# Expert rows scattered to places that travel with them, loaded and summed plainly; weights without padding; one filler product per tile

## The chip, the cores and the metric

The kernel runs on one core of one Trainium2 chip. The metric is the device time of one execution in microseconds; the median of several runs is compared. A profiled execution gives the rows quoted here, and its times are counted from the start of its span.

## The reference

The program is one block of a network. Input x is 4 sequences of 512 tokens with 256 channels.

```
h = layernorm(x) * (1 + ca) + sa;   x = x + ga * attn(h)        # state-space attention, inner width 4096
h = layernorm(x) * (1 + cb) + sb;   x = x + gb * ffn(h)
ffn(h):
  probs = softmax(h @ gate_w.T)                                  # 64 experts
  w, idx = top_k(probs, 6);  w = w / sum(w)
  routed[t] = sum over the 6 experts e of t: w[t,e] * (silu(h[t] @ w1[e].T) @ w2[e].T)    # 256 -> 176 -> 256
  shared = (silu(g) * u) @ shared_down.T,  g, u = split(h @ shared_gate_up.T)              # inner width 352
  return routed + shared
```

All is float32. 2048 tokens with 6 experts each make 12288 pairs of a token and an expert.

## The kernel before

The attention comes first and lasts to about 1110 us. Products in float32 are made of three products each: both factors are split into a high part, which TensorE takes at its faster float32 format, and the rest (`high` on ACT, `low` on DVE or POOL), and `split_mm` adds hi×hi, hi×lo and lo×hi (lines 367 to 369). Loops run on the engines themselves (`Fori`).

While the attention runs, SP also writes zeros over the whole DRAM buffer `grouped` (`fill_zeros`, 64 transfers of 320 KB).

**Routing.** DVE picks six experts per token, and PE and DVE count. Every expert's pairs get whole tiles of 128 rows in `grouped`; there are at most 96 + 64 = 160 tiles (`ETILES`), and that many are always computed. `rows6[token, k]` is the row of a pair, `owner_no[tile]` the expert of a tile. Both are ready at about 1197 us.

**Sends.** `send` on POOL, for each of 16 token tiles: copy h into a send buffer (L1350), add the row numbers into `row_at` (L1338), one small add so that they are written (`pass_by`, L1334), then six indirect DMAs of 128 rows of 1 KB to `grouped` (L1356). Beside it PE, ACT and DVE compute the shared expert, and DVE then works out each pair's weight `share6` with 18 operations (L1211 to L1216).

**Expert loop.** 160 tiles, four per turn of the loop. POOL loads two tiles of rows at a time (`load_rows`, L1368). SP's `load` reads two owners from SBUF into registers (L333), waits until the buffer of the tile four before is free (L335, L336) and loads an expert's w1 and w2 as one block of 128 × 864 columns (L337, 432 KB; w2 has 88 rows and is padded to 128). `store` writes two tiles of results to `outputs` (L342, 256 KB). PE turns the rows (L623), makes the first product for tile i (12 matmuls of 128 columns), the second one for tile i − 1 (6 matmuls of 256 columns), and two filler products (`fill(2)`, L655), whose result nobody reads. ACT makes the high parts and silu, POOL the low part of w1 (L1283 `take`), DVE the other low parts and the copy of the result into `y_rows` (L1231). Before the loop PE runs 24 fillers.

**Gather.** For each token tile POOL again adds the row numbers and starts six indirect DMAs that fetch the rows of the six pairs from `outputs` (L1399). DVE multiplies them by the shares and adds (L1265, L1269), PE turns the sum (L688), DVE adds it into `x_all` (L1274), and SP stores each sequence when it is done (L357).

The order on each engine is the order of the code; there is no scheduler. Each engine waits on semaphores. SP, POOL and ACT start DMAs in that order too, so a wait on a queue holds what stands behind it.

## Time and profile before

| | us |
|---|---|
| median of 3 runs | 1912.36 (1911.58 to 1915.92) |
| profiled execution, time | 1900.93 |
| its span | 1898.9 |
| granted TensorE clock, mean | 0.889 of full |

| engine | busy us | share |
|---|---|---|
| PE | 1525.1 | 80% |
| DVE | 1271.4 | 67% |
| ACT | 928.8 | 49% |
| POOL | 839.1 | 44% |

The profiled execution is 11.4 us faster than the median, so a difference worked out on it is applied to the median. The page has the span in 40 slices of 47.5 us:

```
PE   6689998799996899999986999740599999999000
DVE  3568886588886688875888855460266666666344
ACT  3465554555554655546555533210377777777000
POOL 0343442434433443434334400687555555554676
PEclk9799999899998999998999985875799999999555
DMA  4012221022220122210222200222499999998333
```

Slices 24 to 28 (counted from 1) are the routing and the sends, 29 to 37 the expert loop, 38 to 40 the gather. SP has no row of its own: its instructions are DMA issues, waits and register work, which are not counted as busy, so its load has to be read from the instructions of its lines.

### The profile page before, as it was taken

What the parts mean: (1) busy time and instruction counts of PE and PEld (TensorE: products, weight loads), DVE (VectorE), ACT (ScalarE), POOL (GpSimd) and SP (SyncE); (2) the same over time, 40 slices, a digit from 0 to 9 for tenths busy, and PEclk for the clock granted to TensorE, in tenths of its full rate; (3) what the DMA queues carried; (4) which work ended last, traced back from release to release, by engine and by line L of the source; (5) the groups of instructions that cost most, each with busy time, mean ns of one, the idle gap of its engine ahead of it and who ended that gap; (6) DMA issues with size and microseconds to landing.
All of it is one profiled execution on the core that took longest, in us unless ns stands there. A gap on an engine that the chain in (4) does not pass through costs nothing. (4 is left out here: it accounts for less than half of the span.)

```text
span 1898.9 us, 35408 instructions
## 1 busy us (share of the span) xinstructions
PE 1525.1 (80%) x9480; PEld 1154.6 (61%) x9480; DVE 1271.4 (67%) x2089; ACT 928.8 (49%) x1696; POOL 839.1 (44%) x810
## 2 busy tenths in 40 slices
PE   6689998799996899986999978740599999999000
PEld 5466665566664666655666648530488988888000
DVE  3568886588886688875888855460266666666344
ACT  3465554555554655546555533210377777777000
POOL 0343442434433443434334400687555555554676
PEclk9799999899998999998999985875799999999555
DMA  4012221022220122210222200222499999998333
GB/s 136 1 56 94 88 91 47 8 94 86 94 84 10 49 92 94 88 53 0 94 94 83 84 10 1 99 78 91 124 283 279 291 283 282 285 284 252 107 112 102
DMA packets 110563, 217.46 MB, mean 115 GB/s; under 512 B 14160, under 2 KB 51536, under 8 KB 110416
## 3 DMA queue, kind: packets, MB, share of 16 engines
q1 hardware_dynamic: 94928, 171.07, 28.7%
q0 software_dynamic: 15616, 46.15, 7.4%
q8 instruction: 9, 0.15, 0.0%
q14 instruction: 10, 0.08, 0.0%
HBM read 160.55 MB, written 56.62 MB: 114 GB/s over the span
## 5 line engine op out<-in xcount | busy, mean ns | idle before, releaser
L1296 POOL TENSOR_TENSOR ssq<-ssq,ysq 128x512 f32<-128x512 f32 x128 | 164.4, 1285 | 463.9 <-ACT ysq L752 463.9
L965 DVE SCALAR_TENSOR_TENSOR e<-bank,scal,e 128x511 f32<-128x511 f32 (+2 forms) x384 | 287.1, 748 | 56.6 <-ACT e L747 19.2
L367 PE MATMUL bank<-h_hi,wi_hi 128*128 x512 | 238.6, 466 | 19.1 <-POOL wi_lo L1283 14.5
L442 PE MATMUL bank<-e,wn 128*128 128x512 f32 x512 | 252.8, 617 | 0.0
L1283 POOL TENSOR_TENSOR ew_lo<-ew,ew_hi 128x352 fp32r<-128x352 f32 x160 | 153.6, 960 | 186.9 <-ACT ew_hi L698 186.8
L369 PE MATMUL bank<-h_hi,wi_lo 128*128 x512 | 206.1, 403 | 0.0
L368 PE MATMUL bank<-h_lo,wi_hi 128*128 x512 | 202.3, 395 | 0.0
L747 ACT ACTIVATE e<-bank,scal 128x512 f32<-128x512 f32 x128 | 99.6, 778 | 195.7 <-PE bank L369 195.7
L1283 POOL TENSOR_TENSOR wi_lo<-wi,wi_hi 128x512 fp32r<-128x512 f32 x128 | 165.1, 1290 | 53.2 <-ACT wi_hi L698 53.2
L655 PE MATMUL bank<-h_hi,consts_r 128*128 128x512 f32 x344 | 107.9, 400 | 95.5 <-DMA x_rows<-grouped 95.5
L367 PE MATMUL bank<-hw_hi,ew_hi 128*88 128x128 f32 x640 | 159.6, 254 | 0.3 <-POOL ew_lo L1283 0.3
L759 ACT ACTIVATE e<-e 128x512 f32<-128x512 f32 x128 | 80.8, 631 | 159.0 <-DVE e L965 158.8
L1000 DVE TENSOR_TENSOR m<-el,gmask 128x1024 f32<-128x1024 f32 x128 | 156.3, 1221 | 0.1
L368 PE MATMUL bank<-hw_lo,ew_hi 128*88 128x128 f32 x640 | 151.6, 242 | 0.0
L369 PE MATMUL bank<-hw_hi,ew_lo 128*88 128x128 f32 x640 | 151.5, 242 | 0.0
L367 PEld LDWEIGHTS bank<-h_hi,wi_hi 128*128 128x128 f32 x512 | 97.9, 191 | 87.3 <-issue 70.4
L698 ACT ACTIVATE ew_hi<-ew 128x864 fp32r<-128x864 f32 x160 | 146.2, 914 | 3.5 <-DMA ew<-expert_w 3.4
L878 DVE TENSOR_TENSOR hid_lo_rows<-hid_rows,hid_hi_rows 88x256 fp32r<-88x256 f32 x160 | 67.9, 425 | 119.4 <-ACT hid_hi_rows L698 119.4
L436 PE MATMUL bank<-m,xt 128*64 128x128 f32 x2048 | 140.1, 279 | 6.9 <-DVE xt L1006 6.8
L436 PEld LDWEIGHTS bank<-m,xt 128*64 128x64 f32 x2048 | 109.2, 136 | 53.1 <-issue 42.1
L442 PEld LDWEIGHTS bank<-e,wn 128*128 128x128 f32 x512 | 87.0, 189 | 84.5 <-issue 82.5
L1315 POOL TENSOR_TENSOR mov_lo<-at_lo,consts 128x1024 fp32r<-128x1024 f32 x32 | 83.9, 2625 | 108.1 <-DVE mov_hi L977 108.1
(239 smaller groups left out, 3809.7 us busy)
## 6 DMA issues: line engine op xcount, KB each, us to landing
ew<-expert_w SPq DMA_DIRECT2D x160, 432.0 KB, 4.7
wi<-in_w SPq DMA_DIRECT2D x128, 256.0 KB, 2.6
grouped<-zeros_out SPq DMA_DIRECT2D x64, 320.0 KB, 2.7
x_rows<-grouped POOLq DMA_DIRECT2D x80, 256.0 KB, 5.3
outputs<-y_rows SPq DMA_DIRECT2D x80, 256.0 KB, 5.2
wo<-out_w SPq DMA_DIRECT2D x128, 128.0 KB, 2.3
x_all<-x_t SPq DMA_DIRECT2D x4, 512.0 KB, 8.6
out_t<-x_all SPq DMA_DIRECT2D x4, 512.0 KB, 3.5
```

What stands on the lines that cost most here:

```text
L367: mm(out, w_hi, x_hi, start=first, stop=False)
L368: mm(out, w_hi, x_lo, start=False, stop=False)
L369: return mm(out, w_lo, x_hi, start=False, stop=last)
L436: i = mm(p_y[head, t * P:(t + 1) * P], xt[:, t, head], m[:, t, hd, :], start=True, stop=True)
L442: i = mm(p_out[k][:, :], wn[:, par, k * P:(k + 1) * P], y[:, par, :], start=do_out == "first", stop=do_out == "last")
L655: mm(bank[6][:, :], ident_r, h_hi[:, 0, 0:SEQ], start=True, stop=True)
L698: return f(dst, src, ACT.Identity)
L747: f(acc[:, par, :], p_hid[:, :], ACT.Identity, bias=col(TAP_AT + TAPS), scale=col(TAP_AT + TAPS - 1)).then_inc(S["tap0"], 1)
L965: v.scalar_tensor_tensor(dst[:, d:], src[:, 0:SEQ - d], taps(TAPS - 1 - d), dst[:, d:], ALU.mult, ALU.add).then_inc(S[done], 1)
L1000: v.tensor_tensor(m[:, :, :, :].rearrange("p t h (r l) -> p (t h) r l", l=CHUNK), e[:, :, None, :].broadcast_to([P, TILES * 2, CPT, CHUNK] ...
L1283: return g_.tensor_tensor(dst, src, hi.bitcast(F32), ALU.subtract)
L1296: g_.tensor_tensor(ssq[:, :], ssq[:, :], ysq[:, :], ALU.add).then_inc(S["ssq_done"], 1)
```

## The change

`grouped` changes its form. Each expert has a fixed region of 2176 rows (`REGION`), and one more region of 128 rows (`SPARE`) holds zeros. A row has 260 columns: 256 of h and four that hold the pair's own number, token × 6 + k, as an integer. A row without a pair holds the number `NOWHERE`. Rows past an expert's count have to be zeros, so SP writes 128 rows of zeros behind each expert's last pair, once the counts are known (64 transfers of 133 KB with 64 value loads); `fill_zeros` in the attention is gone.

DVE writes the sent rows with their numbers (`send_rows`: a copy of 128 × 6 × 256 and one of 128 × 6 × 4), into four buffers; four token tiles before the share weights, then one after each unit of the shared expert. POOL only starts the 96 indirect DMAs. The send buffers share their SBUF with `x_rows` and `ew`, so no weights can be loaded before the last row has been sent; DVE then clears the part of `ew` that the shorter w2 doesn't fill.

In the expert loop SP loads, for every tile alone, w1 (128 × 352), w2 (88 × 2 × 256) and the rows (128 × 260), with a value load for the owner and one for the tile's first row. The loops are unrolled into straight code. POOL writes each result with an indirect DMA to the row of `outputs` whose number lies in `x_rows`' column 256; numbers past the end are skipped. PE makes one filler per tile. The outputs of a token then stand together, and the gather is 16 plain loads of 768 KB on SP (`got`, four buffers).

```diff
-ZERO_COLS = EROWS * EMB // (BATCH * PAIRS // 2 * P)
+ROW = EMB + 4
+REGION = TOKENS + P
+SPARE = EXPERTS * REGION
+XD, YD, GD, HD = 12, 6, 4, 4
+NOWHERE = 1 << 20
...
+            with ExitStack() as early:
+                h_send = sb("h_send", [P, HD, TOP_K, ROW], on=early)
+            with ExitStack() as late:
+                got = sb("got", [P, GD, TOP_K, EMB], on=late)
+            x_rows = sb("x_rows", [P, XD, ROW], on=part)
             ew = sb("ew", [P, DEEP, ECOLS], on=part)
...
 SP
-                    fill_zeros(b, jj)
...
-            def load(n, h):
-                i_ = DEEP * n + 2 * h
-                owners = [sp.value_load(owner_no[0:1, bass.ds(i_ + c, 1)], min_val=0, max_val=EXPERTS - 1) for c in range(2)]
-                for c, e in enumerate(owners):
-                    sp.wait_ge(S["w_lo"], START["w_lo"] + i_ + c - 3)
-                    sp.wait_ge(S["w2_lo"], START["w2_lo"] + i_ + c - 3)
-                    sp.dma_start(ew[:, 2 * h + c, :], expert_w[bass.ds(e, 1), :, :].rearrange("a p n -> p (a n)"))\
-                        .then_inc(S[f"w_in{2 * h + c}"], 16)
-            def store(n, h):
-                sp.wait_ge(S["row_done"], START["row_done"] + DEEP * n + 2 * h + 2)
-                sp.dma_start(tile_pair(outputs, n, h), y_rows[:, 2 * h:2 * h + 2, :]).then_inc(S[f"row_out{h}"], 16)
...
+            def load_weights(i):
+                e = sp.value_load(owner_no[0:1, i:i + 1], min_val=0, max_val=EXPERTS - 1)
+                sp.wait_ge(S["w_lo"], START["w_lo"] + i - 3)
+                sp.wait_ge(S["w2_lo"], START["w2_lo"] + i - 3)
+                sp.dma_start(ew[:, i % DEEP, 0:W1_COLS], expert_w1[bass.ds(e, 1), :, :].rearrange("a p n -> p (a n)"))\
+                    .then_inc(S[f"w_in{i % DEEP}"], 16)
+                sp.dma_start(ew[0:IHALF, i % DEEP, W1_COLS:ECOLS].rearrange("p (h n) -> p h n", h=2),
+                             expert_w2[bass.ds(e, 1), :, :, :].rearrange("a h p n -> p (a h) n"))\
+                    .then_inc(S[f"w_in{i % DEEP}"], 16)
+            def load_rows(i):
+                row = sp.value_load(first_row[0:1, i:i + 1], min_val=0, max_val=SPARE)
+                if i >= XD:
+                    j = i - XD
+                    sp.wait_ge(row_out[j % YD], 16 * (j // YD + 1))
+                sp.dma_start(x_rows[:, i % XD, :], grouped_rows[bass.ds(row, P), :]).then_inc(x_in[i % XD], 16)
+            sp.wait_ge(S["fill_rows"], 1)
+            for e in range(EXPERTS):
+                row = sp.value_load(fill_row[0:1, e:e + 1], min_val=0, max_val=SPARE - P)
+                sp.dma_start(grouped_rows[bass.ds(row, P), :], zeros_out[:, :]).then_inc(S["xs_zero"], 16)
+            sp.wait_ge(S["owners"], 2)
+            sp.wait_ge(S["xs_zero"], 16 * (EXPERTS + 1))
+            for q in range(HD):
+                sp.wait_ge(S[f"sent{q}"], 16 * TOP_K * GTILES // HD)
+            sp.wait_ge(S["zeros_set"], 3)
+            for i in range(DEEP + 2):
+                load_rows(i)
+                if i < DEEP:
+                    load_weights(i)
+            for i in range(DEEP, ETILES):
+                load_weights(i)
+                if i + 2 < ETILES:
+                    load_rows(i + 2)
+            for j in range(ETILES - YD, ETILES):
+                sp.wait_ge(row_out[j % YD], 16 * (j // YD + 1))
+            for g in range(GTILES):
+                if g >= GD:
+                    sp.wait_ge(S["acc_chain"], START["acc_chain"] + TOP_K * (g - GD + 1))
+                sp.dma_start(got[:, g % GD, :, :], outputs[g * P * TOP_K:(g + 1) * P * TOP_K, :]
+                             .rearrange("(p k) n -> p k n", k=TOP_K)).then_inc(S[f"got{g % GD}"], 16)
...
 PE
-                fill(2)
+                fill(1)
...
 DVE
+            def send_rows(g):
+                dve.wait_ge(S["h_copied"], g // TILES + 1)
+                if g >= HD:
+                    dve.wait_ge(S[f"sent{g % HD}"], 16 * TOP_K * (g // HD))
+                v.tensor_copy(h_send[:, g % HD, :, 0:EMB], ht[:, g:g + 1, :].broadcast_to([P, TOP_K, EMB])).then_inc(S["h_ready"], 1)
+                v.tensor_copy(h_send[:, g % HD, :, EMB:ROW].bitcast(U32),
+                              dest_no[:, g, :, None].broadcast_to([P, TOP_K, ROW - EMB])).then_inc(S["h_ready"], 1)
...
+            for q in range(HD):
+                dve.wait_ge(S[f"sent{q}"], 16 * TOP_K * GTILES // HD)
+            v.memset(ew[P // 2:P, :, W1_COLS:ECOLS], 0.0).then_inc(S["zeros_set"], 1)
...
 POOL
+            def scatter(i):
+                pool.wait_ge(S["row_done"], START["row_done"] + i + 1)
+                g_.indirect_dma_start(outputs, bass.IndirectOffsetOnAxis(x_rows[:, i % XD, EMB:EMB + 1].bitcast(U32), 0),
+                                      y_rows[:, i % YD, :], None, bounds_check=TOKENS * TOP_K - 1, oob_is_err=False)\
+                    .then_inc(row_out[i % YD], 16)
+            for i in range(ETILES):
+                first_weights(i)
+                if i >= 3:
+                    scatter(i - 3)
```

How instructions move, at three places. SP's queue in the expert loop, before; one half turn, which serves two tiles (`ISA` are register and check instructions, TENSOR_LOAD is the value load):

```order
L342 DMA outputs<-y_rows 128x2x256
L333 ISA
L333 TENSOR_LOAD owner_no
L333 ISA x3
L333 TENSOR_LOAD owner_no
L333 ISA x2
L337 ISA
L337 DMA ew<-expert_w 128x864
L335 REGISTER_ALU
L337 ISA
L337 DMA ew<-expert_w 128x864
```

After, SP's queue for one tile:

```order
L336 TENSOR_LOAD owner_no
L336 ISA x2
L339 ISA
L339 DMA ew<-expert_w 128x352
L341 DMA ew<-expert_w 88x2x256
L347 TENSOR_LOAD first_row
L347 ISA x2
L351 ISA
L351 DMA x_rows<-grouped 128x260
```

SP has two value loads and three transfers for one tile, where it had two value loads and three transfers for two.

POOL in the expert loop, before (two tiles):

```order
L1368 DMA x_rows<-grouped 128x2x256
L1371 REGISTER_ALU
L1283 TENSOR_TENSOR ew_lo<-ew,ew_hi 128x352
L1371 REGISTER_ALU
L1283 TENSOR_TENSOR ew_lo<-ew,ew_hi 128x352
```

POOL after, from the last send into the loop (`hsw` is the buffer that `y_rows` lies in):

```order
L1354 DMA grouped<-h_send,rows 139392x260 x96
L1301 TENSOR_TENSOR ew_lo<-ew,ew_hi 128x352 x4
L1365 DMA outputs<-hsw,x_rows 12288x256
L1301 TENSOR_TENSOR ew_lo<-ew,ew_hi 128x352
L1365 DMA outputs<-hsw,x_rows 12288x256
```

The load of rows has left POOL for SP, and an indirect store per tile has come to POOL from SP's plain one.

The gather, before, on POOL:

```order
L1338 ISA
L1338 TENSOR_TENSOR row_at<-rows,no 128x6
L1396 ISA
L1334 TENSOR_TENSOR passing<-no 128x1
L1399 DMA ht<-outputs,row_at 128x256 x6
```

After, on SP, behind its last loads of weights:

```order
L339 DMA ew<-expert_w 128x352
L341 DMA ew<-expert_w 88x2x256
L376 DMA got<-outputs 128x1536 x16
L380 DMA out_t<-x_all 256x1x512 x4
L79 UNCONDITIONAL_BRANCH
```

96 indirect loads on POOL have become 16 plain ones on SP.

## Rows read from the trace of the kernel before

**Rows 1.** stretches: length, busy us of PE, PEld, DVE, ACT, POOL, clock, DMA share, GB/s
```profile
1110.00:1197.00 87.00, 67.94 (x288) 56.40 (x288) 45.06 (x133) 25.98 (x38) 0.03 (x1) 0.60 0.00 1
1197.00:1352.00 155.00, 54.08 (x217) 41.54 (x218) 48.98 (x55) 16.83 (x26) 122.35 (x147) 0.68 0.27 96
1360.00:1756.00 396.00, 388.04 (x3508) 352.76 (x3509) 271.59 (x636) 305.48 (x636) 204.06 (x237) 1.00 0.90 278
```

**Rows 2.** timeline of PE in the loop: start, length in us, engine, line, tiles
```profile
1502.19 0.30 PE L367 MATMUL bank<-hw_hi,ew_hi 128*88 128x128 f32 x1
...
1503.96 0.63 PE L655 MATMUL bank<-h_hi,consts_r 128*128 128x512 f32 x2
...
1504.56 0.30 PE L367 MATMUL bank<-hw_hi,ew_hi 128*88 128x128 f32 x1
```

**Rows 3.** SP's queue, waits from 1380 to 1740 us: total us, times, longest
```profile
SPq L336 <- DVE ew_lo L878: 80.2, 72, 1.9
```

**Rows 4.** SP's queue, line 333, ns min/median/max, first and last start
```profile
L333 SPq FUSED_REGOPS  x312: 37/152/179, 1197.6 to 1744.2; - x156
L333 SPq TENSOR_LOAD <-owner_no x160: 263/284/1117, 1197.1 to 1743.2; - x160
```

**Rows 5.** SP's queue, line 337, ns min/median/max
```profile
L337 SPq DMA_DIRECT2D ew<-expert_w x160: 332/333/351, 1198.6 to 1746.2; - x160
```

**Rows 6.** SP's queue, line 342, ns min/median/max
```profile
L342 SPq DMA_DIRECT2D outputs<-y_rows x80: 372/407/676, 1368.4 to 1758.5; - x80
```

**Rows 7.** timeline, first loads and first send: start, length in us
```profile
1196.97 1.79 POOL L1350 TENSOR_TENSOR x_rows<-ht,consts 128x256 f32<-128x256 f32 x1 [91.92 <-DVE rows L1175]
...
1198.64 0.93 SPq L337 DMA_DIRECT2D ew<-expert_w  x2
...
1200.36 1.64 POOL L1356 DMA_INDIRECT grouped<-x_rows,row_at  x1 [1.18 <-issue]
```

**Rows 8.** instruction groups of the loop: count | busy us, mean ns | idle before
```profile
L1283 POOL TENSOR_TENSOR ew_lo<-ew,ew_hi 128x352 fp32r<-128x352 f32 x159 | 152.7, 960 | 186.8 <-ACT ew_hi L698 186.8
```

**Rows 9.** DMA packets, MB, share of 16 engines, 1348 to 1352 us (x_rows)
```profile
q0 software_dynamic: 158, 0.52, 45.0%
```

**Rows 10.** the same, 1756 to 1762 us (y_rows stores)
```profile
q1 hardware_dynamic: 544, 0.52, 26.0%
```

**Rows 11.** the same, 1197 to 1205 us (ew loads)
```profile
q1 hardware_dynamic: 490, 1.53, 58.1%
```

**Rows 12.** timeline of POOL, one token tile of the sends
```profile
1286.98 1.01 POOL L1356 DMA_INDIRECT grouped<-x_rows,row_at  x1
1288.30 0.96 POOL L1356 DMA_INDIRECT grouped<-x_rows,row_at  x1 [0.31 <-issue]
...
1295.64 1.01 POOL L1356 DMA_INDIRECT grouped<-x_rows,row_at  x1
```

**Rows 13.** DVE, the only wide memset (128x640)
```profile
2.04 0.59 DVE L882 MEMSET zeros_out<- 128x640 f32 x1
```

**Rows 14.** DVE, one of the three groups of the share sums, 1230 to 1290 us
```profile
L1214 DVE TENSOR_TENSOR pos<-pos,shares 128x1024 f32<-128x1024 f32 x6 | 7.8, 1292 | 0.2
```

**Rows 15.** timeline, the last send and the first load of rows
```profile
1345.27 0.96 POOL L1356 DMA_INDIRECT grouped<-x_rows,row_at  x1 [0.30 <-issue]
1348.30 1.51 POOL L1368 DMA_DIRECT2D x_rows<-grouped  x2 [2.06 <-issue]
```

**Rows 16.** timeline, end of the loop and the second token tile gathered
```profile
1758.05 0.42 DVE L1231 COPY y_rows<-bank 128x256 f32<-128x256 f32 x1 [0.80 <-PE bank L369]
...
1761.06 0.20 POOL L1338 TENSOR_TENSOR row_at<-rows,no 128x6 uint32<-128x6 uint32 x1 [7.05 <-DMA outputs<-y_rows]
...
1779.08 0.35 DVE L1265 TENSOR_SCALAR ht<-ht,share 128x256 f32<-128x256 f32 x1 [2.73 <-DMA ht<-outputs,row_at]
...
1783.48 0.61 DVE L1274 SCALAR_TENSOR_TENSOR x_all<-bank,mod,x_all 128x128 f32 x2 [0.89 <-PE bank L688]
```

**Rows 17.** timeline, the last sum
```profile
1894.74 0.61 DVE L1274 SCALAR_TENSOR_TENSOR x_all<-bank,mod,x_all 128x128 f32 x2 [0.90 <-PE bank L688]
```

More of the change, by code:

```diff
@@ L340, in store @@
-            def store(n, h):
-                sp.wait_ge(S["row_done"], START["row_done"] + DEEP * n + 2 * h + 2)
-                sp.dma_start(tile_pair(outputs, n, h), y_rows[:, 2 * h:2 * h + 2, :]).then_inc(S[f"row_out{h}"], 16)
-            sp.wait_ge(S["owners"], 1)
-            for n in range(2):
-                for h in range(2):
-                    load(n, h)
-            with sp.Fori(1, ETILES // DEEP - 1) as n:
-                for h in range(2):
-                    store(n - 1, h)
-                    load(n + 1, h)
@@ L352, in _ @@
-            for n in (ETILES // DEEP - 2, ETILES // DEEP - 1):
-                for h in range(2):
-                    store(n, h)
+            def load_weights(i):
[7 more added lines that the diff above has]
+                    .then_inc(S[f"w_in{i % DEEP}"], 16)
@@ L862, in _, with weights @@
-            weights(0, 0)
-            rows_in(0, 0)
-            rows_in(0, 1)
-            with act.Fori(0, ETILES // DEEP - 1) as n:
-                for r in range(DEEP):
-                    step(n, r)
-            for r in range(DEEP):
-                step(ETILES // DEEP - 1, r, ahead1=r < DEEP - 1, ahead=r < DEEP - 2)
+            def weights(i):
+                act.wait_ge(S[f"w_in{i % DEEP}"], 32 * (i // DEEP + 1))
+                act.wait_ge(S["second_mm"], START["second_mm"] + i - 3)
+                high(ew_hi[:, i % DEEP, :], ew[:, i % DEEP, :]).then_inc(S["w_hi"], 1)
@@ L1243, in _ @@
-            rows_in(0, 0)
-            rows_in(0, 1)
-            second_weights(0, 0)
-            for r in range(DEEP):
-                step(0, r, before_it=r > 0)
-            with dve.Fori(1, ETILES // DEEP - 1) as n:
-                for r in range(DEEP):
-                    step(n, r)
-            for r in range(DEEP):
-                step(ETILES // DEEP - 1, r, ahead=r < DEEP - 1, ahead2=r < DEEP - 2)
-            row_out(ETILES // DEEP - 1, DEEP - 1)
-            dve.wait_ge(S["share_chain"], 3 * TOP_K)
@@ L1404 @@
+            for i in range(ETILES - 3, ETILES):
+                scatter(i)
 def kernel(L0_attn_input_states, L0_attn_mask, L0_attn_W_in, L0_attn_conv_w, L0_attn_conv_b, L0_attn_dt_bias,
```

381 lines of the change are left out of this document (169 added, 212 removed).

## The prediction

> **What bounds the kernel now.** I read the table of stretches first [rows 1], because the busy shares of the whole span mix stages with different limits. The attention, up to about 1110 us, keeps its instructions; only SP's fill of `grouped` leaves it, and nobody there waits for that. Four places remain.
>
> The expert loop, 1360 to 1756 us, is PE's: 388.0 of 396 us busy, at a full clock [rows 1]. One tile takes 1504.56 − 1502.19 = 2.37 us where it runs undisturbed [rows 2], and 397.5 / 160 = 2.48 on average. The DMA engines are 90% busy beside it. SP looks idle and is not: in 360 us and 145 tiles its queue waits 80.2 us [rows 3], so it is occupied 280 / 145 = 1.93 us per tile. Keep this number; the change lands on it.
>
> The sends before the loop are POOL's: 8.66 us per token tile, 1.26 from one indirect DMA to the next [rows 12], with 122 of 155 us busy [rows 1]. The gather behind the loop is POOL's again: 7.05 us of idling for the last store, then the sum of a token tile closes every 7.9 us and DVE sits 2.73 us before each [rows 16].
>
> **Sends.** The copy of h, the row numbers and the extra add leave POOL, so 8.66 falls to 6 × 1.264 = 7.58 us per token tile, or 121 for 16. Before, the stretch runs from 1200.36 [rows 7] to 1345.27 + 0.96 = 1346.2 [rows 15]: 145.9. DVE now makes the sent rows. Its copy of 6 × 256 columns costs at most 6 × 0.42 = 2.5 us (the row copy, 256 columns, [rows 16]) against a need every 7.58, so it keeps up while it is not waiting for the shared expert's chain. I allow 4 us for the places where it is: 125.5 (121 to 135), **−20.4**. The routing chain gains some seven DVE operations of 0.15 to 0.3 us, but POOL no longer starts with a copy of 1.79 us and the 1.18 behind it [rows 7]; I take the start as unchanged (−1 to +3). SP's 64 zero fills cost 64 × (0.57 + 0.57) = 73 us (prices below) and lie beside the sends. The 18 share operations (1.29 us each [rows 14], 23 us in all) stand behind the last copy, which is made about 30 us before the last send ends, since four buffers run ahead; they stay covered.
>
> **Hand-over.** Weights are no longer loaded ahead, because the send buffers lie over them. After the last send's issue come 2.4 us of landing (estimate from the 2.06 idle plus the issue in [rows 15]) and the memset of 2048 columns: 640 cost 0.59 [rows 13], so 1.8. SP's first load goes out at 1200.36 + 125.5 + 2.4 + 1.8 = 1330.1. Before, it took 11.7 us from the first load of rows (1348.30 [rows 15]) to the loop (1360), so PE begins near 1341.8.
>
> **The loop: SP.** Before, SP carries for two tiles two value loads, two weight loads and one store. After, for every tile: a value load, the load of w1, the load of w2, another value load, the load of rows. Prices:
> - value load: TENSOR_LOAD 0.284, FUSED_REGOPS 0.152 [rows 4] and a check, with the gaps 0.57. The first two take from 1197.1 [rows 4] to about 1198.4, 1.3 together with a slow first one; that is the upper bound, 0.65.
> - DMA with an address from a register: 0.93 us for two until the second ends, each 0.34 long, so 0.93 − 0.34 = 0.58 from one to the next [rows 5, 7].
> - w2 shares w1's register, so 0.49, between the bare 0.33 [rows 5] and the 0.58; its 176 rows lie between 128 and the 256 that cost 0.407 [rows 6]. The load of rows 0.52.
>
> Sum 0.57 + 0.57 + 0.49 + 0.57 + 0.52 = **2.72 us per tile**, over PE's 2.37 and over all others: PE without one filler 2.37 − 0.22 = 2.15 (two fillers and the transposes lie between 1503.96 and 1504.56, [rows 2]); POOL 0.96 [rows 8] plus an indirect DMA of 0.96 + 0.30 [rows 12] plus a little, 2.3. So SP becomes the bound; the removed filler and the smaller weights buy nothing. All loads: 160 × 2.72 = 435.2, until 1765.3. From the last load to the last row copy: landing, split, two products, copy, about 10.2. The last copy ends at 1775.5 instead of 1758.05 + 0.42 = 1758.5 [rows 16]: **+17.0**.
>
> The DMA engines: a y_rows row of 1024 B costs 0.26 × 16 × 6 / 544 = 46 ns, a 3456 B weight row 0.581 × 16 × 8 / 490 = 152, the x_rows packets 0.45 × 16 × 4 / 158 = 182 [rows 9 to 11]. After, one tile has 128 rows of 1408 B, 176 of 1024, 128 of 1040 and up to 128 scattered: 26 to 31 engine-us, 1.6 to 2.0 us over 16 engines, against 0.90 × 2.48 = 2.2 before. Not the bound. The trace has no transfer of 88 partitions. The Trainium skill ("DMA: Bandwidth & Descriptors", section "Why a DMA increments its semaphore by 16 and not by 1") says a transfer uses the largest count up to 16 that divides its slowest dimension, which makes 11 engines of 88 rows. By that rule the busiest engine would need 2.2 to 2.4 us per tile: still under 2.72, so it moves case C below, not this sum.
>
> **Gather.** Loads are plain and POOL has none of it. Behind the last row copy: the last scatter 3.7 (a store landed in 1761.06 − 1758.47 = 2.6, plus an issue of 1.0), the first load of 768 KB 4.4 (the two x_rows loads, 256 KB each, took 3.3), then DVE alone: from TENSOR_SCALAR at 1779.08 to 1783.48 + 0.61 [rows 16] are 5.0 us, 5.07 with the step to the next, × 16 = 81.1. Together 89.2, where the kernel before needs 1894.74 + 0.61 − 1758.47 = 136.9 [rows 16, 17]: **−47.7**. The load of 768 KB per 5.07 us is 155 GB/s, under the loop's 278 [rows 1]. The store of the result is unchanged.
>
> **Sum.** +17.0 − 47.7 = −30.7 (the −20.4 is inside the 17.0, since it moves SP's start). The profiled execution took 1900.9, so 1870 for it; the median of the runs, 1912.4, gives **1881.7**. A comparison of this kernel can tell about 0.2%, 3.8 us, from no change.
>
> **Rivals.** The loop decides: 0.01 us per tile are 1.6 us, and no gain is left at 2.72 + 30.7 / 160 = 2.91.
>
> *B, value loads stall, slower.* SP's straight price before is 0.57 + 0.58 + 0.25 = 1.40 per tile, yet it is occupied 1.93. The 0.53 between is in the value loads, whose longest is 1.117 against a median of 0.284 [rows 4]. If such a stall comes once per tile, 2.72 + 0.5 = 3.2 us, the last copy ends at 1330 + 515 + 10 = 1855, and the time is 1912 + 97 − 48 = 1961. For it: the DMA work per tile stays similar, and now two loads per tile stand in it. Against: the long ones are about one in two, the short ones being as short as in an idle chip, and in the loop two loads stand back to back, behind a store of 256 rows; after the change none stands behind another. The Trainium skill (same page, "Latency and other measured facts") gives about 600 ns as the floor of such a load; the trace has 263, so the measurement stands, and by the page the tile would be 3.35 and the time 1982. A second mechanism points the same way: with PE waiting about a fifth of the time, its clock may fall. At 78% busy it was granted 0.60 before the sends, and 1.00 at 98% in the loop [rows 1]. At half clock the products of a tile need over 3.4 us.
>
> *C, SP is cheaper than its straight price, or issues overlap.* Then PE sets the pace, between its 2.15 without the filler and the 2.37 of before, from 1341.8: with 3 us to the last copy that ends at 1689 to 1724, and the time is 1795 to 1830. By the page's rule on 88 rows the 2.2 to 2.4 would give 1803 to 1835. Against it: the gaps between SP's instructions are in [rows 7] and have nothing to overlap with.
>
> *D, part of a stall,* 2.89 to 2.93: no change within 0.2%.
>
> **Chances.** Forecast, 2.65 to 2.89 per tile, 1871 to 1908: 0.48. B with its second mechanism, above 2.93: 0.32. C: 0.12. D: 0.08. So faster 0.60, same 0.08, slower 0.32. The range leaves out C and the top of B, a fifth together: 1835 to 1962.
>
> **What would show it.** SP's queue without waits for DVE in the loop, the same period of 2.7 on PE, with PE idle "from DMA ew" or "x_rows"; TENSOR_LOAD medians near 0.28 with few long ones; sends at 1.26 each and ending near 1326; got loads ahead of DVE at 5.07 per token tile. Long TENSOR_LOADs mean B, a granted clock under 0.9 its second half, SP waiting on DVE or on row_out means C. It is wrong in front if DVE's copies space the sends over 8 us.

## The result and the profile after

The change makes the kernel 1% slower: 1934.1 us against 1914.2 (medians of 11 runs each), ratio 1.010 with a 95% interval of 1.0068 to 1.0132. The forecast was 1882 and the range 1835 to 1962; the time lies in the range, but on the other side of no change. Single runs lie further apart than before: 1920 to 1953 us, where the kernel before has 1911 to 1919. Two of the 11, at 1953 us, count as slow runs; the median of the other nine is 1931.7, still 0.9% above the kernel before.

The profile read here is that of run e12, the changed kernel once more (1933 us, span 1931.2), because the first profiled execution was one of its longest runs. Three stretches of it, the sends, the loop and the gather; the columns are those of [rows 1]:

```profile
1195.00:1342.00 147.00, 66.59 (x214) 47.88 (x212) 63.04 (x85) 15.66 (x25) 101.65 (x96) 0.66 0.39 136
1359.00:1851.00 492.00, 404.97 (x3310) 346.35 (x3308) 288.57 (x632) 297.18 (x628) 406.69 (x316) 0.94 0.63 183
1851.00:1931.00 80.00, 10.57 (x32) 4.63 (x32) 52.99 (x129) 0.00 (x0) 1.12 (x2) 0.50 0.52 184
```

The loop of [rows 1] lasted 396 us with PE 98% busy; now it is 492 us with PE at 82% and no engine above 83%. The granted clock in it is 0.94 where it was 1.00. The gather takes 80 us in place of 143. Counting from the last copy of a row, the end comes 76.4 us later (1851.2 to 1927.6), where it was 136.9.

SP's instructions in the loop (ns minimum, median, maximum), the lines of one tile in their order: owner, w1, w2, first row, rows. They answer to [rows 4 to 6]:

```profile
L336 SPq TENSOR_LOAD <-owner_no x160: 263/270/600, 1343.4 to 1838.2; - x160
...
L339 SPq DMA_DIRECT2D ew<-expert_w x160: 6/338/1246, 1344.2 to 1839.2; - x160
...
L341 SPq DMA_DIRECT2D ew<-expert_w x160: 319/365/1223, 1344.7 to 1839.7; - x160
...
L347 SPq TENSOR_LOAD <-first_row x160: 267/495/1008, 1342.3 to 1834.4; - x160
...
L351 SPq DMA_DIRECT2D x_rows<-grouped x160: 90/343/368, 1343.0 to 1835.4; - x160
```

And all waits of SP's queue from the sends to the end (total, times, longest); they answer to [rows 3]:

```profile
SPq L355 <- DVE fill_row L1156: 95.7, 1, 95.7
SPq L376 <- DVE ht L1287: 49.1, 12, 5.3
SPq L360 <- DMA grouped<-h_send,rows: 16.2, 1, 16.2
SPq L380 <- DVE x_all L1292: 16.0, 2, 15.6
SPq L372 <- DMA outputs<-hsw,x_rows: 14.0, 3, 9.6
SPq L361 <- DVE ew L1260: 3.6, 1, 3.6
```

Line 355 is the wait before the zero fills, 360 and 361 that for the sends, 372 to 380 belong to the gather. Between the first load of a tile at 1342 and the last at 1840 us SP does not wait once: no row for its wait on the buffers (line 338) or on the stores. It works 497.7 us for 160 tiles, 3.11 us each. In [rows 3] it had waited 80 us.

The value load in front of w1 costs 0.27 us, as in the quiet chip; the one behind w2's transfer costs 0.495. All else is within 0.1 us of the prices predicted: from w2's issue to the next instruction it is 0.40 where 0.49 was set, and w1's issue with its value load takes 1.20 where 1.14 was set.

The time balance against the profiled execution before:

| term | predicted | measured (e12) |
|---|---|---|
| first send | 1200.4 | 1195.2 |
| first to last send | 125.5 | 141.9 |
| last send to SP's first load | 4.2 | 5.2 |
| SP's loads, 160 tiles | 435.2 (2.72 each) | 497.7 (3.11 each) |
| last load to last row copy | 10.2 | 11.2 |
| last row copy to last sum | 89.2 | 76.4 |
| change of the span | −30.7 | +32.3 |

The medians differ by 20 us and the two profiled executions by 32, because the one before was 11 us faster than its median and e12 2 us slower. Where those 13 us lie can't be told from one profile of the kernel before.

### The profile page after: what moved, and what is told of

The parts are those of the page before. It is cut to its first block and busy times, and to the rows that moved or that the text cites. A ratio compares the mean times of both kernels' runs of the same rounds, so it can differ in the third digit from the quotient of the medians.

```text
span 1950.7 us, 33924 instructions
## 1 busy us (share of the span) xinstructions
PE 1542.3 (79%) x9324; PEld 1147.1 (59%) x9324; DVE 1304.3 (67%) x2126; ACT 923.3 (47%) x1696; POOL 930.5 (48%) x714
## 5 line engine op out<-in xcount | busy, mean ns | idle before, releaser
L1314 POOL TENSOR_TENSOR ssq<-ssq,ysq 128x512 f32<-128x512 f32 x128 | 164.4, 1284 | 460.9 <-ACT ysq L763 460.9
L1365 POOL DMA_INDIRECT outputs<-hsw,x_rows x160 | 268.0, 1675 | 32.9 <-issue 27.8
L390 PEld LDWEIGHTS bank<-hw_hi,ew_hi 128*88 128x88 f32 x640 | 103.5, 162 | 106.6 <-POOL ew_lo L1301 106.1
L1354 POOL DMA_INDIRECT grouped<-h_send,rows x96 | 98.6, 1027 | 139.6 <-DVE h_send L1196 101.2
L879 DVE TENSOR_TENSOR hw_lo<-bank,hw_hi 128x256 fp32r<-128x256 f32 x160 | 67.8, 424 | 142.5 <-ACT hw_hi L709 139.9
```

Of the source, the lines that this page charges most:

```text
L390: mm(out, w_hi, x_hi, start=first, stop=False)
L1314: g_.tensor_tensor(ssq[:, :], ssq[:, :], ysq[:, :], ALU.add).then_inc(S["ssq_done"], 1)
L1354: g_.indirect_dma_start(grouped_rows, bass.IndirectOffsetOnAxis(rows6[:, g, k:k + 1], 0), h_send[:, g % HD, k, :], None).then_inc(S[f"sent ...
L1365: g_.indirect_dma_start(outputs, bass.IndirectOffsetOnAxis(x_rows[:, i % XD, EMB:EMB + 1].bitcast(U32), 0), y_rows[:, i % YD, :], None, bo ...
```

## The experiments

All ratios are against the kernel before on the same chip. The columns of the windows are again those of [rows 1]; where nothing else is said they cover 1420 to 1700 us, in the middle of the loop.

### Who binds the loop

**e4, a plain store in place of the scatter.**

```diff
-                g_.indirect_dma_start(outputs, bass.IndirectOffsetOnAxis(x_rows[:, i % XD, EMB:EMB + 1].bitcast(U32), 0),
-                                      y_rows[:, i % YD, :], None, bounds_check=TOKENS * TOP_K - 1, oob_is_err=False)\
-                    .then_inc(row_out[i % YD], 16)
+                pool.dma_start(outputs[i * P:(i + 1) * P, :], y_rows[:, i % YD, :]).then_inc(row_out[i % YD], 16)
```

> The changed kernel, but POOL stores each tile's results with a plain transfer to rows of its own, not to the rows that the index names, so the sums take wrong rows. It leaves the scattering out. Theory S (SP binds): POOL's step falls from 1.68 to about 0.7 us and the loop does not get shorter by more than what SP gains by less disturbance, under 15 us in all; ratio 1.00 to 1.01. Rival P (POOL binds the loop): the period falls by up to 0.7 us per tile, 60 to 110 us.

Measured: 1.0137 (1.0101 to 1.0173), 1943 us. The period of the row copies is 3.10 us.

```profile
1420.00:1700.00 280.00, 229.58 (x1871) 196.79 (x1870) 158.26 (x357) 169.38 (x358) 127.76 (x179) 0.94 0.70 202
```

```profile
POOL ew_lo L1301 <- ACT ew_hi L709: 151.8, 90, 3.0
```

POOL falls from 83% busy to 128 of 280 us, and waits instead for ACT's high part, that is for weights. The loop is not a microsecond shorter. POOL does not bind it. The time is a little over the expected 1.00 to 1.01, for a reason ahead of the loop (see e2 below).

**e6, without the value load of the owner.**

```diff
-                e = sp.value_load(owner_no[0:1, i:i + 1], min_val=0, max_val=EXPERTS - 1)
+                e = i % EXPERTS
```

> The changed kernel without the value load of the owner: the weights come from a fixed expert, i mod 64, so the expert lookup is left out. Theory S (SP binds the loop at 2.95 to 3.06 us per tile): SP's step falls by about 0.6 to 2.4, and POOL's 2.7 (seen with one weight transfer) binds instead: the loop loses 0.3 to 0.35 us per tile, 48 to 56 us in all, ratio near 0.983. Rival D (the number of transfers or of small packets sets the period, not SP's instructions): the period stays near 3.0.

Measured: 0.982 (0.9755 to 0.9889), 1884 us; the period is 2.74.

```profile
1420.00:1700.00 280.00, 241.91 (x2115) 210.09 (x2114) 208.31 (x405) 189.56 (x403) 257.68 (x203) 0.99 0.75 216
```

```profile
SPq L338 <- DVE ew_lo L879: 53.8, 100, 1.6
```

One register load less per tile takes 0.35 us off each tile, 50 us off the kernel, with the same transfers and bytes. SP begins to wait (0.54 us in each of 100 tiles), and POOL is busy 258 of 280 us: it is the next bound, at 2.74.

**e1, one padded transfer for both weights.** The `load` of the kernel before comes back:

```diff
-                sp.dma_start(ew[:, i % DEEP, 0:W1_COLS], expert_w1[bass.ds(e, 1), :, :].rearrange("a p n -> p (a n)"))\
-                    .then_inc(S[f"w_in{i % DEEP}"], 16)
-                sp.dma_start(ew[0:IHALF, i % DEEP, W1_COLS:ECOLS].rearrange("p (h n) -> p h n", h=2),
-                             expert_w2[bass.ds(e, 1), :, :, :].rearrange("a h p n -> p (a h) n"))\
-                    .then_inc(S[f"w_in{i % DEEP}"], 16)
+                sp.dma_start(ew[:, i % DEEP, :], expert_w[bass.ds(e, 1), :, :].rearrange("a p n -> p (a n)"))\
+                    .then_inc(S[f"w_in{i % DEEP}"], 16)
```

> The changed kernel, but w1 and w2 come again as one padded transfer of 432 KB per tile. Theory S (SP's queue binds the expert loop: it never waits there, and serves a tile in 2.95 us median, 3.08 mean): SP loses one DMA issue of 0.46 and the long value load behind it, so its period falls to about 2.3, and the loop goes to the next engine, POOL, 0.94 + 1.68 for the indirect store + 0.2 = 2.8. Loop -45 us, whole kernel 0.985 of the kernel before. Rival P (POOL already binds, or the DMA engines do): the loop stays or gets longer, since 45 KB more are moved per tile; ratio 1.01 or more.

Measured: 0.983 (0.9777 to 0.9889), 1886 us, period 2.72.

```profile
1420.00:1700.00 280.00, 241.29 (x2125) 209.16 (x2125) 210.20 (x407) 190.61 (x406) 258.85 (x204) 0.99 0.84 246
```

```profile
SPq L338 <- DVE ew_lo L876: 44.3, 105, 1.6
```

The DMA engines move more (246 GB/s against 192 in the same stretch of e7, below) and are 84% busy, and the loop is still 0.35 us per tile shorter. So the padding that the change removed had cost nothing that counted, and the second issue that replaced it, with the longer value load behind it (e14), cost 0.35 us per tile. It is 80 KB more per tile, 432 in place of 352, not the 45 of the expectation. Here too the next bound is POOL, 259 of 280 us.

**e7, two fillers as before.** `fill(1)` becomes `fill(2)`.

> The changed kernel with two filler products per tile, as before. Theory S: PE has 0.5 us or more of idle time per tile, so 0.22 us more work moves nothing: within 5 us of the changed kernel. Rival: the granted clock in the loop, 0.97 with one filler, rises to 1.00 and the loop gets a little shorter (up to -8 us), or PE is on the path and the loop gets 20 to 35 us longer.

Measured: 1.0082 (1.005 to 1.0113), 1929 us, period 3.06.

```profile
1420.00:1700.00 280.00, 237.81 (x1986) 198.97 (x1987) 164.06 (x362) 169.20 (x360) 241.21 (x181) 1.00 0.66 192
```

The same time as with one filler, so the removed product bought nothing, as predicted. The clock in this stretch is 1.00, where e12 has 0.95.

**e14, w2 as 128 rows.** The term of the sum that was wrong is the value load behind w2. Two causes were possible: the shape of that transfer, or two issues in a row.

```diff
-                sp.dma_start(ew[0:IHALF, i % DEEP, W1_COLS:ECOLS].rearrange("p (h n) -> p h n", h=2),
-                             expert_w2[bass.ds(e, 1), :, :, :].rearrange("a h p n -> p (a h) n"))\
+                sp.dma_start(ew[:, i % DEEP, W1_COLS:ECOLS], expert_w2[bass.ds(e, 1), :, :].rearrange("a p n -> p (a n)"))\
```

> The changed kernel, but w2 comes as 128 rows of 512 columns (padded) in place of 88 x 2 rows of 256; w1 and w2 stay two transfers. It settles the mis-sized term: the value load behind w2's issue takes 0.49 us in place of 0.27. Theory W (its shape, 176 rows, makes it): the load falls to 0.27 to 0.37, the issue itself from 0.40 to 0.33, the period from 2.95 to about 2.7 (POOL's bound), 25 to 45 us less. Rival V (a value load behind two issues in a row is long, whatever the shape): the load stays near 0.49, and the period at 2.9 or more, the time within 8 us.

Measured: 0.9997 (0.9964 to 1.0029), 1919 us. First the value load of the first row, then w2's issue:

```profile
L346 SPq TENSOR_LOAD <-first_row x160: 222/272/602, 1361.8 to 1825.9; - x160
...
L341 SPq DMA_DIRECT2D ew<-expert_w x160: 332/333/1803, 1364.2 to 1830.8; - x160
```

```profile
1420.00:1700.00 280.00, 229.41 (x2005) 195.55 (x2005) 181.32 (x381) 179.51 (x380) 250.64 (x191) 1.00 0.79 230
```

The value load is back at 0.272. The median period of the row copies falls from 3.02 (e12) to 2.75, the mean from 3.09 to 2.90, and from the first row copy to the last it is 461.2 us where e12 has 492.2: 31 us less, inside the 25 to 45 of Theory W. The median time gains only about 15. In this profile the loop starts 19.5 us later than in e12 (1361.8 against 1342.3, the first starts in the lines), since the sends end later and the shares are not done when they end (e2 below). So the transfer of w2 makes the load behind it long. Which feature of it does, the 176 pieces, the 1 KB that each has or the 88 partitions, was not separated.

The number of short rows alone is not the rule. In the kernel before, a value load right behind the store of 256 rows of 1 KB is short and the next one is long; the 77 first ones have a median of 0.28 us and none over 0.30, the 77 second ones a median of 0.86. One pair:

```profile
L342 SPq DMA_DIRECT2D outputs<-y_rows x1: 406/406/406, 1503.8 to 1503.8; - x1
...
L333 SPq TENSOR_LOAD <-owner_no x1: 268/268/268, 1504.3 to 1504.3; - x1
...
L333 SPq TENSOR_LOAD <-owner_no x1: 983/983/983, 1505.0 to 1505.0; - x1
```

What makes single tiles longer by up to a microsecond is still there: w2's issue of 0.33 us at times takes far longer (maximum above). Its cause was not found.

### The sends

In the changed kernel DVE, PE and ACT stand still together at times while POOL sends. One such place in e12, start and length, with the idle time ahead and its releaser in brackets:

```profile
1233.84 0.40 PE L392 MATMUL bank<-h_hi,shw_lo 128*96 x1
...
1264.63 0.59 ACT L838 ACTIVATE hsw<-bank 96x512 f32<-96x512 f32 x1 [37.39 <-remote]
```

PE's last product of a unit of the shared expert ends at 1234.2, and ACT, which waits for nothing else, starts on it at 1264.6: 30 us late. The wait is put down to "remote", since PE had long been done; PE's semaphore update came late. Something wider is slow at the same time: SP, in the middle of its zero fills, takes 0.7 us for register instructions that wait for nothing and usually take 0.02 to 0.15. Both end at 1264.6 us.

```profile
L355 SPq FUSED_REGOPS  x5: 688/700/724, 1233.7 to 1262.5; - x5
```

It is not code being loaded, as far as the profile shows: its instruction queues move nothing between 1221 and 1284 us. In the kernel before ACT's waits for the same product (total, times, longest) are these:

```profile
ACT hs L828 <- PE bank L369: 40.5, 12, 14.2
```

Its longest, 14.2 us, is the first one, where PE itself begins late; between the two halves of the tokens it is 8.2. None is put down to "remote".

**e3, the zeros written during the attention.** SP's 64 value loads and fills beside the sends go; `fill_zeros` comes back with the new rows:

```diff
+            def fill_zeros(b, jj):
+                region = grouped_rows[0:SPARE, :].rearrange("(e r) n -> e r n", r=REGION)
+                sp.dma_start(region[bass.ds(b * (PAIRS // 2) + jj, 1), 0:2 * P, :].rearrange("a (t p) n -> p (a t) n", p=P),
+                             zeros_out[:, None, :].broadcast_to([P, 2, ROW])).then_inc(S["xs_zero"], 16)
...
-            for e in range(EXPERTS):
-                row = sp.value_load(fill_row[0:1, e:e + 1], min_val=0, max_val=SPARE - P)
-                sp.dma_start(grouped_rows[bass.ds(row, P), :], zeros_out[:, :]).then_inc(S["xs_zero"], 16)
```

> The changed kernel, but the zeros are written during the attention, 64 transfers of 256 rows at the start of each expert's region, as the kernel before did; no value load and no transfer of zeros beside the sends. (Enough where no expert has more than 256 pairs, as here.) Theory Z: SP's zero fills beside POOL's sends make the stalls of 30, 10 and 15 us in which PE, ACT and DVE stood still between 1229 and 1338 us, and the first sends of 1.3 to 1.9 us. Expected: sends at 1.26 throughout, no gap over 10 us, -15 to -30 us, and a spread of the runs of a few us. Rival F (the stalls come from fetching straight-line code, or from the order of DVE's copies): stalls remain, less than -5 us.

Measured: 1.0047 (1.0033 to 1.0061), 1921 us. First send to last, 138.6 us. The last products of the first half on PE, and the operation of DVE that waits for them:

```profile
1245.50 1.05 PE L613 MATMUL bank<-hw_lo,shd_hi 96*128 96x512 f32 x2
...
1269.56 2.73 DVE L1232 SCALAR_TENSOR_TENSOR x_all<-bank,mod,x_all 128x512 f32<-128x512 f32 x4 [24.29 <-remote]
```

The products end at 1246.6 (1245.50 + 1.05), DVE goes on 23 us later. The spread shrinks to 9 us (10 runs) and the kernel gains some 10, but the late updates stay. The zero fills are not their cause; Theory Z falls in its main part.

**e5, one POOL operation between the token tiles.**

```diff
             for g in range(GTILES):
                 pool.wait_ge(S["h_ready"], 2 * (g + 1))
+                pool.wait_ge(S["gap"], g)
+                g_.tensor_tensor(gap[:, :, :], ones[:, None, :].broadcast_to([P, KE, P]),
+                                 ones[:, None, :].broadcast_to([P, KE, P]), ALU.add).then_inc(S["gap"], 1)
```

> The changed kernel, with one addition of 128 x 256 on POOL (0.73 us, its result used by nobody) before the six sends of each token tile, where the kernel before had its copy. Theory G: in the changed kernel POOL's indirect DMAs follow each other without a gap for 48 or more, and PE's semaphore updates then come 10 to 30 us late, so PE, ACT and DVE stand still; with the gap, as in the kernel before, none comes over 3 us late. Expected: sends end where they did or up to 10 us earlier, in spite of 16 x 0.73 us more work, shares hidden behind them, whole kernel -5 to -20 us and runs within 8 us of each other. Rival (the stalls have to do with SP's fills, the four buffers or the straight code): stalls as before, time the same or up to 12 us longer.

Measured: 1.0091 (1.0062 to 1.012), 1934 us.

```profile
ACT hsw L839 <- remote: 46.6, 5, 11.4
DVE hsw L1214 <- issue: 41.0, 5, 10.2
```

No wait is longer than 11.4 us, but there are more of them, and the shared expert needs as long as in e12 (PE's last product of it ends 124 us after the first send, in e12 120). Half of Theory G: in this profile the lateness is smaller, and it has not ended.

**e9, three operations and a wait, as in the kernel before**, on top of e3:

```diff
+                pool.wait_ge(S["gap"], 3 * g)
+                g_.tensor_tensor(gap[:, :, :], ones[:, None, :].broadcast_to([P, KE, P]),
+                                 ones[:, None, :].broadcast_to([P, KE, P]), ALU.mult).then_inc(S["gap"], 1)
+                g_.tensor_tensor(gap2[:, 0:6], ones[:, 0:6], ones[:, 0:6], ALU.add).then_inc(S["gap"], 1)
+                pool.wait_ge(S["gap"], 3 * g + 2)
+                g_.tensor_tensor(gap2[:, 6:7], ones[:, 0:1], ones[:, 0:1], ALU.add).then_inc(S["gap"], 1)
```

> The kernel with the zeros written during the attention (its stalls stayed), and before the six sends of each token tile three small POOL operations with a wait between the second and the third, in time and kind those of the kernel before (0.73, 0.2 and 0.2 us); their results are used by nobody. Theory G, sharpened: PE's updates come late only where POOL's indirect DMAs are not broken up as in the kernel before. Expected: no idle time of DVE or ACT over 4 us behind a finished product of PE, the shared expert done within 100 us of the first send. Rival (it is another thing of the new sends: four buffers, rows of 1040 B, straight code): idle times of 5 to 10 us as with one operation, the shared expert needs 120 us.

Measured: 1.0134 (1.0111 to 1.0158), 1939 us; the sends take 150.4 us.

```profile
ACT hw_hi L715 <- DVE hsw L1219: 70.6, 12, 8.3
DVE h_send L1202 <- DMA grouped<-h_send,rows: 62.9, 11, 6.3
...
ACT hsw L844 <- PE bank L398: 33.1, 3, 16.3
```

The "remote" waits are gone, with straight code, four buffers and rows of 1040 B as in the changed kernel, so none of these alone makes them. ACT waits for DVE, DVE for the sends that it is meant to wait for. The longest wait for PE, 16.3 us, is again the first one (14.2 before), and 15.0 lie between the halves. PE's last product of the shared expert ends 108 us after the first send, so the expected 100 are missed. The kernel before needs 56: in the new order DVE makes one token tile's sent rows after each unit and waits for a free buffer each time, so the shared expert goes at the pace of the sends even without a late update. Putting the work back keeps PE's updates prompt, and it is no gain: the kernel is 18 us slower than e3.

**e13, a wait between two one-column operations**, on top of e8 below:

```diff
+                pool.wait_ge(S["gap"], 2 * g)
+                g_.tensor_tensor(gap2[:, 0:1], ones[:, 0:1], ones[:, 0:1], ALU.add).then_inc(S["gap"], 1)
+                pool.wait_ge(S["gap"], 2 * g + 1)
+                g_.tensor_tensor(gap2[:, 1:2], ones[:, 0:1], ones[:, 0:1], ALU.add).then_inc(S["gap"], 1)
```

> The combined version, and before the six sends of each token tile POOL makes a one-column addition, waits for it, and makes another. Theory G (PE's late updates need unbroken runs of indirect DMAs): 16 x 0.5 us more work on POOL, but the waits of 10 to 30 us behind finished products go, the shared expert ends earlier and the last send ends at 1325 to 1332 us in place of 1330 to 1338, the same in every run: 0 to -10 us on 1843, all runs within 5 us. Rival (the 0.73 us operation is what broke them up): gaps of 5 to 30 us stay, and it costs 5 us or more.

Measured: 0.972 (0.9685 to 0.9755), 1860 us, 17 more than without it.

```profile
ACT hsw L836 <- remote: 61.8, 5, 28.0
```

A wait of 28 us is left: the small operations and the wait alone do not do it. Whether the longer operation, the pace of the sends or all together matter stays open. The pace is a rival that no run excludes. One token tile's sends take 7.6 to 8.3 us in most of e12, 8.6 here and 8.5 in e5 (medians), all with late updates; without them it is 9.1 in the kernel before and 9.3 in e9. A run that only spaces the sends, without more work on POOL, is missing.

**e2, the share operations inside the loop.** The 18 operations of line 1236 to 1241 follow every fourth tile's row copy, one at a time:

```diff
+                if i >= 8 and i % 4 == 0 and i // 4 - 2 < 3 * TOP_K:
+                    share_step(i // 4 - 2)
```

> The changed kernel, but the 18 DVE operations that work out the shares run inside the expert loop, one every fourth tile, in place of standing between the last send and SP's first load of rows. Theory: after the last send they stood alone on the path, from 1341 to 1363 us of the changed kernel's profile. Expected -22 us, ratio 0.998. Rival: DVE in the loop delays others by as much, then no change, 1.010.

Measured: 1.0072 (1.0048 to 1.0095), 1925 us. SP's first value load of a row comes at 1333.9 (the first start in this line):

```profile
L347 SPq TENSOR_LOAD <-first_row x160: 268/494/982, 1333.9 to 1823.3; - x160
```

In e12 it is at 1342.3, in the first profile of the changed kernel at 1366.1. There the last copy of sent rows ended at 1325.2, 10 us before the last send, and the shares stood behind it until 1363.7. That is no rare case. From the end of the last send to SP's first load it takes 3.9 us in each of the five profiles with the shares in the loop (e2, e8, e10, e11, e13). In the ten that have them before the loop it takes 4 to 7 us in four (e3, e9, e12, e7), 13 in e5, and 20 to 31 in five (the first profile, e1, e4, e6, e14). The expected 22 us are the price of such a run; the median gains 6 to 9. That this is also why single runs of the changed kernel lie so far apart fits the numbers (33 us, with the shares in the loop 11 in four runs), but few runs were profiled.

### A version that beats both

**e8**: one padded transfer (e1), the shares in the loop (e2), and the low part of w1 on DVE, two tiles ahead, so that POOL has only the scatter:

```diff
             for i in range(ETILES):
-                first_weights(i)
-                if i >= 3:
-                    scatter(i - 3)
+                scatter(i)
...
 DVE
                 if i + 1 < ETILES:
                     second_weights(i + 1)
+                if i + 2 < ETILES:
+                    first_weights(i + 2)
...
 ACT
-                if i + 1 < ETILES:
-                    weights(i + 1)
+                if i + 2 < ETILES:
+                    weights(i + 2)
```

> A version meant to beat both: the changed kernel with one padded transfer per expert, the share operations inside the loop, and the low part of w1 made by DVE, two tiles ahead, in place of POOL. Per tile: SP 0.57 + 0.58 + 0.57 + 0.52 = 2.24 plus up to 0.2 of long value loads, POOL 1.6 + 0.3 = 1.9, PE 2.15, DVE 2.0 + 0.45 = 2.45. Theory: the slowest of these, 2.45, in place of 3.06: the loop loses 0.6 x 160 = 96 us, the hand-over up to 20 more; 1800 to 1840 us, ratio 0.94 to 0.96. Rival: the indirect stores or the transfers slow each other down and the period stays at 2.7: 1870, ratio 0.977.

Measured: **0.964** (0.961 to 0.9668), 1843 us against 1914, just over the range expected. The period is 2.54.

```profile
1420.00:1700.00 280.00, 246.12 (x2280) 229.10 (x2279) 246.82 (x556) 202.52 (x433) 157.75 (x109) 1.00 0.86 260
```

```profile
SPq L338 <- DVE ew_lo L877: 21.6, 40, 1.1
```

PE and DVE are busy 88%, the DMA engines 86%, SP waits a little: nothing stands out any more.

**e10**, on top: `fill(40)` before the wait for the first rows in place of `fill(24)` behind it.

> The combined version, but PE makes its fillers (40 in place of 24) while the last sends and the first load of rows are under way, not behind that load. Theory: the 24 fillers, 7 us, stand alone on the path between the first rows and the loop. Expected -4 to -7 us on the combined version's 1843. Rival: the clock has dropped again by the time the rows come, or nothing moves, since weights or DVE are as late: 0 to +3 us.

Measured 0.965 (0.9631 to 0.9671), 1847 us: no gain. From SP's first load to the first row copy it is 17.9 us in both. The first weights are as late as the fillers, so the rival holds.

**e11**, on top of e10: POOL makes the low part of w1 for even tiles, DVE for odd ones.

> As the one with early fillers, and POOL makes the low part of w1 for the even tiles, DVE for the odd ones. In the combined version's loop DVE is busy 88%, PE 88%, the DMA engines 86%, POOL 56%, at 2.54 us per tile. Theory: DVE sets that pace; with 0.25 us less per tile on it the period falls to 2.40 to 2.45, 15 to 22 us less. Rival: SP or the DMA engines set it, no change, or POOL with two kinds of work becomes late and it gets slower.

Measured 0.972 (0.9696 to 0.9744), 1858 us: slower.

```profile
1420.00:1700.00 280.00, 247.09 (x2271) 224.66 (x2269) 232.53 (x500) 204.97 (x432) 223.32 (x161) 0.99 0.86 259
```

DVE has less to do (233 us), and the mean period is 2.60 all the same, with a median of 2.29. DVE alone did not set the pace; even and odd tiles now alternate between short and long (1.95 and 3.24 us in the middle of the loop).

**e12**, the changed kernel once more.

> The changed kernel once more, unaltered, beside the others on the same chip, to have its profile in a run without long stalls beside the sends. By the theory that the runs differ by how long PE's updates wait beside the sends: the expert loop has the period of 3.04 to 3.06 us again, and what differs from the first profile lies before the loop.

Measured 1.0093 (1.0069 to 1.0116), 1931 us. The row copies have a period of 3.09 (3.06 in the first profile), a little over the expected band; SP's first load is 24 us earlier. The two profiles differ before the loop, as expected.

## Why the prediction was wrong

**The bound was named rightly, and its price too low.** "So SP becomes the bound" holds: SP never waits (e12), relief of POOL does nothing (e4), and taking one value load off SP gives 50 us (e6). The forecast was faster all the same, because the sum "0.57 + 0.57 + 0.49 + 0.57 + 0.52 = 2.72" put the value load behind w2 at the price of one in a quiet chip. It costs 0.495 in place of 0.27, so the undisturbed tile takes 2.94: 0.22 × 160 = 35 us. The rest of the 62.5 us on this term are single tiles: 48 of them are longer by 0.2 to 1.1 us, which makes the mean 3.11. The prediction's own break-even stood at 2.91, so this one term was enough to turn 31 us gained into no change; e14, which takes it away, comes to 0.9997. The single long tiles and the sends made the kernel slower than that.

POOL was mis-sized too: "a little, 2.3" took the indirect DMA at its price in the quiet sends, 0.96. In the loop it takes 1.8, and POOL then needs 2.74 per tile (e6, e1). With SP at the predicted 2.72 the two would have stood level.

**Rival B was the right one, for a part of its reason.** It said 3.2 us per tile from stalls of value loads, 1961 us; the tile came to 3.11 and, with a gather faster than predicted, 1934. The price of 0.57 had been taken from [rows 7], the first loads, though [rows 4] showed a maximum of 1.117 and SP's occupied time 0.53 us per tile over its straight price. The reading that these 0.53 are all in the value loads was wrong: the 154 loads of the loop have a mean of 0.525 us against the 0.284 used, 0.24 of the 0.53; the rest was not looked for. I argued that the long loads came from two loads back to back behind a store of 256 rows and would go. That pattern did go, and another came: e14 shows that in this kernel the load behind the 88 × 2 rows of w2 is long and the one behind 128 rows is not. The Trainium skill's page "DMA: Bandwidth & Descriptors" ("Latency and other measured facts") gives about 600 ns as the floor of such a load; the trace does not agree, the shortest took 263 ns in both kernels.

**B's second mechanism.** The granted clock in the loop fell from 1.00 to 0.94, with PE busy 82%. It was not what bound the loop: with two fillers it was at 1.00 between 1420 and 1700 us and the time the same (e7).

**Sends: "−20.4".** The first part was right: POOL sends every 1.265 us, and DVE's copy costs 0.96 us, less than the 2.5 allowed. What failed is "I allow 4 us": the sends take 141.9 us against 125.5. POOL waits 12 us for DVE's rows, in three places, because DVE stood behind late updates of PE, up to 30 us late, which nothing in the trace before showed (e3, e5, e9). Another 9.5 us are sends longer than the 0.96 us taken for each: 17 of the 96 take 1.1 to 2.2 us. The kernel before had 5.3 us of these, and the price of one quiet token tile [rows 12] left them out. I had the removed POOL work down as pure gain.

**Start, fills and shares.** The first send came 5.2 us earlier than assumed; the bounds had −1 to +3. The hand-over took 1 us more. "They stay covered" failed: about 30 us were set for 23 us of work, so 7 us of lateness were enough. In e12 the last copy ends 24 us before the last send and 1.3 us of the shares stick out; in six of the ten profiles 9 to 27 us do (e2).

**Gather: "−47.7".** The mechanism was right and the size was 12.8 us too small: 60.5 us were gained. The rows of e12, start and length, from the last scatter on:

```profile
1851.97 0.98 POOL L1365 DMA_INDIRECT outputs<-hsw,x_rows  x1 [0.84 <-DVE hsw L1256]
1854.13 16.23 SPq L376 DMA_DIRECT2D got<-outputs  x7
1858.42 0.35 DVE L1283 TENSOR_SCALAR ht<-got,share 128x256 f32<-128x256 f32 x1 [7.22 <-DMA got<-outputs]
...
1862.74 0.34 DVE L1283 TENSOR_SCALAR ht<-got,share 128x256 f32<-128x256 f32 x1
...
1866.54 0.61 DVE L1292 SCALAR_TENSOR_TENSOR x_all<-bank,mod,x_all 128x128 f32<-128x128 f32 x2 [0.85 <-PE bank L699]
1867.07 0.34 DVE L1283 TENSOR_SCALAR ht<-got,share 128x256 f32<-128x256 f32 x1
```

From the last copy (end 1851.2) to the first sum it is 7.2 us, where 8.1 had been set. A token tile takes 1867.07 − 1862.74 = 4.33 us in place of 5.07 [rows 16]: five sums take 2.57 us where they took 3.00, 0.43 of the 0.74. The unrolled code has a fixed column of the shares where the loop had one from a register; that this is the reason was not tried on its own.

**The filler and the padding** bought nothing, as predicted (e7, e1). What the removal of the padding would itself cost was priced too low: it brought the second issue and the longer load behind it, 0.35 us per tile (e1).

**Cases C and D** did not come up. The DMA engines were busy 63% of 3.11 us, 1.96 us per tile, inside the 1.6 to 2.0. The 2.2 to 2.4 for the busiest engine under the rule on 88 rows is too high: with the same prices and 11 engines for w2 it comes to 1.9 to 2.2. The trace does bear on the rule itself. A weight transfer of 128 rows leaves 16 records of its semaphore (640 for 40 transfers in the kernel before). In e12 and e7 no tile's two weight transfers left more than 28, where e14 has up to 32 (many records are missing in all three). That fits a w2 spread over fewer engines than 128 rows are, near the 11 of the rule; what it cost could not be seen with SP binding.

## What to carry to other kernels

An engine that only issues transfers has no row among the busy shares. Add up what its queue carries for one unit of work, and ask first whether an edit that saves bytes adds an issue or a register load. Price such a step from the loaded loop, where the trace has it, and not from the first one in a quiet chip: here 0.2 us of it, 35 us in all, used up a forecast gain of 31.

Work that is hidden behind another engine's needs a margin: here 7 us were left, and in six of ten profiles they were not enough.

When the sum lies within a tenth of its break-even, put the larger part of the chance on the side to which its cheapest prices can only move.

## What the runs showed of the hardware

- PE's semaphore updates came up to 30 us late while POOL issued indirect DMAs with nothing between them; with one operation of 0.73 us per six DMAs the longest was 11 us, with three operations and a wait there was none (e12, e5, e9, a profile each). Whether the work or the slower pace of the sends does it is open. Beside it 35 small register instructions of SP's zero fills took about 0.7 us in e12, where they usually take 0.02 to 0.15.
- A value load on SP takes 0.27 us, and 0.495 right behind the issue of a transfer of 88 × 2 rows (e12), 0.272 behind one of 128 rows (e14). In the kernel before, of two loads behind a store of 256 rows the first took 0.28 and the second 0.86 (medians).
- An indirect DMA of POOL takes 0.98 us with little else going on and 1.6 to 1.8 in the loaded loop, which makes POOL the next bound at 2.7 us per tile (e1, e6):

```profile
L1365 POOL DMA_INDIRECT outputs<-hsw,x_rows x160: 983/1796/1840, 1360.3 to 1852.0; - x160
```
